# First graph layer's mix as three split products instead of one float32 product, with new step orders on all engines

## The edit

The layer 0 mix `a_mix` was one float32 product per graph (transposed weights by projection, 256 columns); it becomes three fp32r products per graph: high weights by high projection, high by low, low by high. For this the projection in PSUM is kept as a high part (ACT) and a low part (DVE, `a_keep_low`), with the two attention columns copied apart in float32, and the transposed weights as a high part (ACT) and a low part (DVE, `a_weights_low`). PE's scores of layer 0 wait for the low part of the projection, and the layer 2 projection, which writes over the weights' bank, waits for the low weights instead of the copy. The step lists of all five engines are in a new order, the boundary of a turn lies elsewhere in them, and the `spare` counts are other ones. In the diff below "..." stands for the order lines, of which only those of `spare` are shown.

```diff
--- before.py
+++ after.py
@@ -89,7 +89,7 @@
 
 FIRST_SPARE = 5
 EARLY, LATE = 4, 28
-LAST_LAG = 11
+LAST_LAG = 12
 
 
 def run_turns(body):
@@ -171,7 +171,7 @@
                 self.p = sb(f"{name}_p", [P, G, P])
                 self.sum = sb(f"{name}_sum", [P, G])
                 self.rsum = sb(f"{name}_rsum", [P, G])
-                self.p_t = sb(f"{name}_p_t", [P, G, P])
+                self.p_t = None if shared else sb(f"{name}_p_t", [P, G, P])
                 self.scored = sem(f"{name}_scored")
                 self.maxing = sem(f"{name}_maxing")
                 self.leaned = sem(f"{name}_leaned")
@@ -214,9 +214,13 @@
         xt0_s = sb("xt0_s", [P, DC, G, P])
         xt0_h = sb("xt0_h", [P, DC, G, P], F32R)
         xt0_l = sb("xt0_l", [P, DC, G, P], F32R)
-        proj0 = sb("proj0", [P, G, D + 2])
+        proj0 = sb("proj0", [P, G, 2])
+        proj0_h = sb("proj0_h", [P, G, D], F32R)
+        proj0_l = sb("proj0_l", [P, G, D], F32R)
+        p0_h = sb("p0_h", [P, G, P], F32R)
+        p0_l = sb("p0_l", [P, G, P], F32R)
         x1 = sb("x1", [P, G, D])
-        att0 = Attention("att0", SLOPE_L0, bank_a1, bank_a1[:, 0:G * P], bank_a1, proj0, D, shared=True)
+        att0 = Attention("att0", SLOPE_L0, bank_a1, bank_a1[:, 0:G * P], bank_a1, proj0, 0, shared=True)
         rsum0 = sb("rsum0", [P, G])
         norm0 = Norm("norm0", bank_a0)
 
@@ -305,6 +309,7 @@
         projected0 = sem("projected0")
         projected1 = sem("projected1")
         proj0_kept, proj1_kept = sem("proj0_kept"), sem("proj1_kept")
+        proj0_hi, proj0_lo, weights0_lo = sem("proj0_hi"), sem("proj0_lo"), sem("weights0_lo")
         gated0 = sem("gated0")
         mixed0, mixed1 = sem("mixed0"), sem("mixed1")
         summed1b = sem("summed1b")
@@ -401,20 +406,20 @@
                 sp.dma_start(unit(out, s.before), result[:, :, :]).then_inc(stored, 16)
 
             def turn(u):
...
 
             run_turns(turn)
             sp.wait_ge(stored, 16 * UNITS)
@@ -566,105 +571,101 @@
                 pool.wait_ge(vec_in, 16 * VECTORS)
 
             def turn(u):
...
 
             pool.memset(ident[:, :], 0.0).then_inc(made, 1)
             pool.memset(eps_c[:, :], EPS).then_inc(made, 1)
@@ -761,6 +762,7 @@
 
             def a_scores(s):
                 pe.wait_ge(proj0_kept, s.n)
+                pe.wait_ge(proj0_lo, s.n * G)
                 scores(s, att0)
 
             def a_turn(s):
@@ -771,8 +773,13 @@
                 if s.n > OUT_AFTER_A:
                     pe.wait_ge(norm4.summed, s.n - OUT_AFTER_A)
                 pe.wait_ge(att0.kept, s.n)
-                for b in range(G):
-                    last = product(bank_a0[:, b * D:(b + 1) * D], [(att0.p_t[:, b, :], proj0[:, b, 0:D])])
+                p_h, p_l = (lambda b: p0_h[:, b, :]), (lambda b: p0_l[:, b, :])
+                w_h, w_l = (lambda b: proj0_h[:, b, :]), (lambda b: proj0_l[:, b, :])
+                for b in range(G):
+                    product(bank_a0[:, b * D:(b + 1) * D], pairs([b], (p_h, w_h), (p_h, w_l)), opens=(b == 0), closes=False)
+                pe.wait_ge(weights0_lo, s.n)
+                for b in range(G):
+                    last = product(bank_a0[:, b * D:(b + 1) * D], pairs([b], (p_l, w_h)), adds=True, closes=(b == G - 1))
                 last.then_inc(mixed0, 1)
 
 
@@ -836,7 +843,7 @@
                     pe.wait_ge(w2_lo, 1)
                 pe.wait_ge(conv_hi, s.n * G - (G - 1 - b))
                 if b == 0:
-                    pe.wait_ge(att0.kept, min(s.n + CONV_AFTER_A, UNITS))
+                    pe.wait_ge(weights0_lo, min(s.n + CONV_AFTER_A, UNITS))
                 high = lambda k: conv_h[:, b, k[0], k[1], :]
                 product(bank_a1[:, b * D:(b + 1) * D],
                         pairs(ALL2, (high, lambda k: w2_h[:, 1 - k[1], k[0], :]),
@@ -979,7 +986,7 @@
 
             def d_ff2(s):
 
-                pe.wait_ge(proj0_kept, min(s.n + OUT_AFTER_A, UNITS))
+                pe.wait_ge(proj0_lo, min(s.n + OUT_AFTER_A, UNITS) * G - 1)
                 pe.wait_ge(relu_hi, s.n)
                 for b in range(G):
                     rows = slice(b * P, (b + 1) * P)
@@ -1002,139 +1009,150 @@
                 last.then_inc(ff2_out, 1)
 
             def turn(u):
-                u.unit(30, 6, spare, 10, bank_b0)
...
+                u.unit(1, 3, spare, 7, bank_c0, HEAD_READ)
+                u.unit(0, 3, spare, 5, bank_a0)
...
+                u.unit(1, 3, spare, 3, bank_c0, HEAD_READ)
+                u.unit(0, 3, spare, 1, bank_b0, W0_COLUMNS)
...
+                u.unit(0, 4, spare, 4, bank_c0, HEAD_READ)
...
+                u.unit(30, 6, spare, 5, bank_b0)
...
+                u.unit(0, 3, spare, 12, bank_b0, W0_COLUMNS)
...
-                u.unit(0, 3, spare, 15, bank_b0, W0_COLUMNS)
...
+                u.unit(31, 6, spare, 10, bank_b0)
...
-                u.unit(0, 2, spare, 5, bank_a1)
+                u.unit(0, 2, spare, 3, bank_a1)
...
-                u.unit(31, 6, spare, 11, bank_b0)
...
+                u.unit(31, 5, spare, 2, bank_b0)
...
+                u.unit(31, 6, spare, 7, bank_b0)
...
+                u.unit(1, 2, spare, 2, bank_c0, HEAD_READ)
+                u.unit(2, 2, spare, 3, bank_c0, HEAD_READ)
...
-                u.unit(31, 6, spare, 7, bank_b0)
...
-                u.unit(1, 2, spare, 8, bank_c0, HEAD_READ)
-                u.unit(0, 2, spare, 4, bank_a0)
...
-                u.unit(0, 3, spare, 3, bank_c0, HEAD_READ)
...
 
             pe.wait_ge(made, 6)
             spare(None, FIRST_SPARE, bank_a1)
@@ -1163,7 +1181,7 @@
 
             def keep_weights(s, att):
                 act.wait_ge(att.turned, s.n)
-                nc.scalar.copy(flat(att.p_t), att.probs).then_inc(att.kept, 1)
+                nc.scalar.copy(flat(p0_h if att is att0 else att.p_t), att.probs).then_inc(att.kept, 1)
 
             def norm_apply(s, norm, dst):
 
@@ -1185,8 +1203,10 @@
                     act.wait_ge(mixed0, s.before)
                 for b, src in enumerate((bank_a0, bank_a1)):
                     act.wait_ge(projected0, s.n * G - (G - 1 - b))
-                    last = nc.scalar.copy(proj0[:, b, :], src[:, 0:D + 2])
+                    last = nc.scalar.copy(proj0[:, b, :], src[:, D:D + 2])
                 last.then_inc(proj0_kept, 1)
+                for b, src in enumerate((bank_a0, bank_a1)):
+                    nc.scalar.copy(proj0_h[:, b, :], src[:, 0:D]).then_inc(proj0_hi, 1)
 
 
             def b_keep_x(s):
@@ -1348,145 +1368,147 @@
                 act.wait_ge(vec_in, 16 * VECTORS)
 
             def turn(u):
...
 
             act.dma_start(vector_row, vectors.rearrange("(a n) -> a n", a=1)).then_inc(vectors_in, 16)
             for k, row in enumerate(ah_rows):
@@ -1550,6 +1572,17 @@
                                                    norm.rstd[:, b:b + 1], ALU.subtract, ALU.mult)
                 last.then_inc(norm.done, 1)
 
+
+            def a_keep_low(s):
+                for b, src in enumerate((bank_a0, bank_a1)):
+                    dve.wait_ge(proj0_hi, s.n * G - (G - 1 - b))
+                    nc.vector.tensor_tensor(proj0_l[:, b, :], src[:, 0:D], proj0_h[:, b, :].bitcast(F32), ALU.subtract)\
+                        .then_inc(proj0_lo, 1)
+
+            def a_weights_low(s):
+                dve.wait_ge(att0.kept, s.n)
+                nc.vector.tensor_tensor(flat(p0_l), att0.probs, flat(p0_h).bitcast(F32), ALU.subtract)\
+                    .then_inc(weights0_lo, 1)
 
             def a_sum(s):
                 dve.wait_ge(x0_in, s.n * 16)
@@ -1755,161 +1788,169 @@
                 nc.vector.tensor_scalar(deg_b[:, :], b2_bc, degree[:, 0:1], None, ALU.mult).then_inc(adj_made, 1)
 
             def turn(u):
...
 
 
             dve.wait_ge(w0_hi, 1)
```

More of the change, by code:

```diff
@@ L403, in turn @@
             def turn(u):
-                u.at(4, load_out)
[L405 to L417, removed]
+                u.main(6, load_next_xt)
+                u.late(6, load_next_xt)
+                u.at(6, load_vectors)
+                u.at(5, load_ff)
+                u.late(7, load_next)
+                u.early(10, store)
+                u.main(11, store)
+                u.at(4, load_l2)
+                u.early(4, load_next_xt)
+                u.early(5, load_next)
+                u.at(0, load_heads)
+                u.main(6, load_next)
+                u.at(4, load_out)
+                u.late(12, store)
             run_turns(turn)
@@ L568, in turn @@
             def turn(u):
-                u.late(3, variance_eps, norm1)
+                u.early(5, c_head_low, 0)
+                u.main(5, c_elu_less, 1)
+                u.main(7, rstd, norm4)
+                u.late(7, rstd, norm4)
+                u.main(5, c_elu_less, 2)
+                u.main(6, d_relu_low)
+                u.early(5, c_elu_less, 2)
+                u.early(7, shift, norm4)
+                u.late(6, d_relu_low)
+                u.late(5, c_elu_less, 2)
+                u.early(6, d_relu_low)
```

(240 more changed lines are left out.)

547 lines of the change are left out of this document (177 added, 370 removed).

## The program it belongs to

```python
def _L0_gnn_ref(x, adj, W, a_src, a_dst):
    Wh = jnp.einsum('bnd,de->bne', x, W)
    e_src = jnp.einsum('bnd,d->bn', Wh, a_src)
    e_dst = jnp.einsum('bnd,d->bn', Wh, a_dst)
    logits = e_src[:, :, None] + e_dst[:, None, :]
    logits = jnp.where(logits >= 0, logits, NEG_SLOPE * logits)
    mask = (adj == 0)[None, :, :]
    logits = jnp.where(mask, -jnp.inf, logits)
    attn = jax.nn.softmax(logits, axis=-1)
    out = jnp.einsum('bnm,bmd->bnd', attn, Wh)      # the mix
    return out
...
x = _layernorm(x + _L0_gnn_ref(x, adj, ...))   # attention, 256 wide
x = _layernorm(x + _L1_gnn_ref(x, adj, ...))   # attention, 128 wide, concatenated with its projection
x = _layernorm(x + _L2_gnn_ref(x, adj, ...))   # graph convolution
x = _layernorm(x + _L3_gnn_ref(x, adj, ...))   # 4 attention heads, output attention, feed-forward
```

## Where the time went without the edit

| | before |
|---|---|
| median of 3 runs | 1043.72 us (1043.62 to 1045.95) |
| profiled execution's own time | 1045.97 us |
| its span in the profile | 1044.1 us |
| granted TensorE clock, mean | 0.994 |
| PE busy | 1020.7 us (98%), 8130 matmul records |
| PE weight loads busy | 1004.5 us (96%) |
| DVE busy | 761.5 us (73%) |
| ACT busy | 839.9 us (80%) |
| POOL busy | 748.9 us (72%) |
| share of PE in the chain that ended last | 94% |

### Profiler output for the unedited kernel

The page is one execution under the profiler, slowest core; times in us unless marked ns, Lnnn a source line. Parts: engine busy times, 40 slices in busy tenths (PEclk is TensorE's granted clock), DMA queues, the critical chain, the costliest instruction groups (busy, mean ns, idle before and its releaser), DMA issues.

```text
span 1044.1 us, 24672 instructions
## 1 busy us (share of the span) xinstructions
PE 1020.7 (98%) x8130; PEld 1004.5 (96%) x8130; DVE 761.5 (73%) x3193; ACT 839.9 (80%) x2540; POOL 748.9 (72%) x1011
## 2 busy tenths in 40 slices
PE   8899999999999999999999999999999999999995
PEld 6699999999999999999999999999999999999994
DVE  4876777777777777777777777777777787777543
ACT  3578888888888888888888888888888888888762
POOL 3566777777777777777777777777777777777762
PEclk8999999999999999999999999999999999999998
DMA  5200010001111101110110111110010011000000
GB/s 167 61 21 22 22 31 32 10 22 32 32 32 31 31 3 30 32 32 31 32 31 2 32 32 31 31 32 27 6 32 32 31 32 32 17 15 12 1 12 31
DMA packets 39557, 30.83 MB, mean 30 GB/s; under 512 B 2435, under 2 KB 39427, under 8 KB 39430
## 3 DMA queue, kind: packets, MB, share of 16 engines
q1 hardware_dynamic: 39136, 29.11, 9.4%
q10 hardware_dynamic: 294, 0.15, 0.1%
HBM read 20.86 MB, written 8.39 MB: 28 GB/s over the span
## 4 chain that ended last, share of the span: by engine, by line
PE 94%; DVE 3%; ACT 1%; POOL 1%; issue 1%; ACTq 0%; POOLq 0%; DVEq 0%
PE bank_c L694 28%; PE bank_d L694 25%; PE bank_a L694 20%; PE bank_b L694 7%; PE bank_c L889 3%; PE bank_c L902 3%; PE bank_a L991 1%; PE bank_b L687 1%; PE bank_d L687 1%; PE bank_b L720 1%; PE bank_d L710 1%; PE bank_d L705 1%; PE bank_b L710 1%; PE bank_a L710 1%; PE bank_b L705 1%
## 5 line engine op out<-in xcount | busy, mean ns | idle before, releaser
L498 POOL TENSOR_TENSOR h_l<-h_s,h_h 128x512 fp32r<-128x512 f32 x128 | 162.7, 1294 | 4.0 <-ACT h_h L1266 3.9
L694 PE MATMUL bank_c<-p_t,proj 128*128 128x128 f32 x1024 | 132.5, 277 | 1.5 <-ACT p_t L1254 0.8
L1664 DVE SCALAR_TENSOR_TENSOR h_s<-elu,bank_c 128x512 f32<-128x512 f32 x128 | 87.8, 686 | 59.9 <-POOL elu L519 59.8
L519 POOL TENSOR_SCALAR elu<-elu 128x512 f32<-128x512 f32 x128 | 79.7, 623 | 64.8 <-ACT elu L1259 64.8
L694 PEld LDWEIGHTS bank_c<-p_t,proj 128*128 128x128 f32 x1024 | 122.1, 191 | 2.6 <-ACT p_t L1254 1.3
L437 POOL TENSOR_TENSOR norm_rstd<-norm_var_eps,half_c 128x2 f32<-128x2 f32 x160 | 110.4, 698 | 4.1
L694 PE MATMUL bank_d<-wo_h,h_h 128*128 128x258 f32 x512 | 105.3, 287 | 0.0
L694 PE MATMUL bank_d<-wo_l,h_h 128*128 128x258 f32 x512 | 103.2, 283 | 0.0
L1248 ACT ACTIVATE p<-z,neg_max 128x128 f32<-128x128 f32 x256 | 100.4, 410 | 0.0
L1234 ACT COPY proj<-bank_c 128x344 f32<-128x344 f32 x192 | 86.1, 448 | 16.3 <-PE bank_c L694 13.9
L1549 DVE TENSOR_SCALAR x<-bank_a,norm_moments,norm_rstd 128x256 f32<-128x256 f32 x128 | 63.6, 539 | 48.6 <-POOL norm_rstd L437 48.3
(11 more groups left out here) (193 smaller groups left out, 3345.3 us busy)
## 6 DMA issues: line engine op xcount, KB each, us to landing
xt_s<-x_t_in_dram SPq DMA_DIRECT2D x64, 128.0 KB, 3.3
x<-x_in_dram SPq DMA_DIRECT2D x32, 256.0 KB, 3.0
out_dram<-result SPq DMA_DIRECT2D x32, 256.0 KB, 3.3
wh_stage<-wh_in_dram SPq DMA_DIRECT2D x4, 256.0 KB, 6.0
h_s<-wo_in_dram SPq DMA_DIRECT2D x1, 1024.0 KB, 7.8
p<-w_t_in_dram SPq DMA_DIRECT2D x1, 512.0 KB, 6.2
p_t<-ff_in_dram SPq DMA_DIRECT2D x2, 256.0 KB, 3.9
w_s<-w_in_dram SPq DMA_DIRECT2D x1, 256.0 KB, 2.7
```

The source lines that it names most:

```text
L498: pool.tensor_tensor(h_l[:, h, :, :, :], h_s[:, h, :, :, :], h_h[:, h, :, :, :].bitcast(F32), ALU.subtract).then_inc(h_lo, 1)
L519: pool.tensor_scalar(elu3[:, h % 2, :], elu3[:, h % 2, :], 1.0, -1.0, ALU.mult, ALU.add)\
L694: last = nc.tensor.matmul(dst, left, right, start=(opens and not adds and k == 0), stop=(closes and k == len(pairs) - 1))
L1664: nc.vector.scalar_tensor_tensor(h_s[:, h, :, :, :].rearrange("p c b n -> p (c b n)"), elu3[:, h % 2, :], 0.0, (bank_c0, bank_c1)[h % 2][: ...
```

## Measured

Change in run time: +0.21%.

| | before | after |
|---|---|---|
| median | 1043.7 us (1043.41 to 1045.95, 18 runs) | 1046.38 us (1044.93 to 1049.58, 18 runs) |
| ratio | | 1.0021, interval 1.0014 to 1.0028 |
| profiled execution's own time | 1045.97 us | 1046.45 us |
| its span | 1044.1 us | 1044.7 us |
| PE busy, matmul records | 1020.7 us, 8130 | 1019.3 us, 8196 |

The kernel became 0.21% slower, about 2.2 us (the ratio is that of the means; the medians lie 2.7 us apart). The execution that was profiled for the kernel before took 2.3 us more than that kernel's median; a second profile of it (own time 1043.89 us, span 1042.1 us) was taken later, and the first units are compared with that one.

The account below looks back on a forecast made before the run. The prediction took PE to bound the kernel where the change acts, and summed 1043.7 - 5.1 (PE's gain) + about 0.7 (lost in the first units) = 1039.3 us, with 1036.0 to 1044.5 us as the range.

Parts of the forecast that it names:

- What bounds the middle: From 200 to 400 us PE is busy all 200.00 us, so shortening PE's list shortens the time.
- The price of the mix: Layer 0 mix: 0.87 us becomes 0.71 us, PE gaining 0.16 us a unit, 5.1 us over 32 units.
- The other engines in the middle: DVE rises from 76% to about 80%, ACT gains well under 0.7 us a unit; nearly no waits.
- The strongest way to the other side: Low parts late in DVE's list: PE waits 0.3 us a unit, 9.6 us, 1049 us; over 0.3% slower has 0.10.
- The first units: First 50 us, PE not the limit: high part's copy and two subtractions lose about 1 us, perhaps hidden by new order.
- The end: The kernel's end has no layer 0 in it, and no change was put there.

## Afterwards

### Why the prediction was wrong

The prediction was 1039.3 us, made of 5.1 us gained by PE and 0.7 us lost in the first units; measured were 1046.38 us against 1043.7 us, ratio 1.0021 (1.0014 to 1.0028). How far PE has come is read here from the starts of the layer 0 projections, one in each unit (from one to the next is the distance of two units), in profiles whose own times lie within 0.2 us of their kernels' medians (for the kernel before that is a second profile, of an execution of 1043.89 us). Behind the 7th projection two profiles of the kernel before agree to 0.1 us, so there every kernel's profile serves.

The main cause: before the 7th projection, where PE isn't full, the changed kernel loses 4.6 us and not 0.7 us, mostly by new links between engines that PE waits for and by the clock. Behind it the cheaper mix gains 3.4 us and the new order costs 1.3 us, so that only about 2.0 us of the 4.6 us come back.

**What bounds the middle: right.** From 200 to 400 us PE is busy 199.97 of 200 us after as it was 200.00 before, and a unit is as long as PE's list.

**The price of the mix: right.** 0.87 us of float32 products were to become six fp32r products of 0.118 us, 0.71 us. The trace shows 0.71 us. Between two kernels with the same order, the old mix and the new, the distance of two units fell from 30.67 to 30.53 us, 0.14 of the 0.16 us forecast. What was too large is the count: 0.16 us times 32 units takes the gain for granted in the first units too. From the 7th projection to the end it is 3.4 us with the order held; ahead of it no gain shows. Three products are cheaper than one because one float32 product of 256 columns takes 0.43 us (0.87 us for two), 3.7 times the 0.118 us of an fp32r product. The Trainium skill, "FP8 and Floating Point Precision", section "TensorE Precision Notes", says that a true FP32 product takes four passes through the array; the trace, at 3.7, is close to that.

**The other engines in the middle: right on their load, wrong on the order.** DVE was forecast at 80% and stands at 79.7%; the low parts aren't waited for in the middle. But the prediction took the new order as neutral, with no term for it in the sum. It isn't: with the new order and the old mix a unit took 30.67 us, where the kernel before took 30.62 us. In the new order ACT runs an exponential of layer 3 ahead of the second copy of the head weights; the copy ends at 523.24 us and the head mix, whose first record starts at 523.30 us, takes 1.15 us and not 1.05 or 1.10 us for its eight records. A unit's head mix takes 3.66 us of PE's time where it took 3.62 us, which is all but the whole 0.05 us. From the 7th projection to the end that order costs 1.3 us. With only these two ACT steps exchanged the hold-up at the head mix went, but ACT stood idle for 0.50 us in front of the copy, its copy of layer 1's projection came late, a unit took 30.81 us and the kernel 1053.76 us. So at these steps the lists have 0.06 us (head mix) and 0.25 us (layer 1's scores: the copy ends at 524.04 us, they start at 524.29 us) of slack, and the price of an order can't be had from the engines' shares.

**The strongest way to the other side: it named the right parts and the wrong place.** Low parts that come late in each unit were to cost 0.3 us a unit. The changed kernel shows none of it. With the split mix put into the old order it happened, at 0.19 us a unit; that kernel took 1056.39 us, and 8.6 us of its loss also lie before the 7th projection.

**The first units: this is the step that failed.** The prediction put 0.7 us on them (about 1 us for the longer chain, less a little for the new order) and counted the gain of 0.16 us for them besides. Against the kernel before, the changed kernel's second layer 0 projection starts 3.2 us later, its fourth 4.4 us and its seventh 4.6 us. What the two traces show in it:

- New links, 2.1 us. From the end of the first projection (10.44 us before, 10.89 us after) to the scores it was 0.46 us and is 1.49 us: two small copies, two casts and two subtractions stand where two copies stood. In the second unit PE waits another 1.07 us for the low weights, whose subtraction stands behind other steps in DVE's list: the high part is there at 34.89 us and the subtraction starts at 36.28 us. The prediction counted the high part's copy and its two subtractions, about 1 us in all, and not the wait for the low weights.
- The clock, about 1.6 us. The first projection takes 2.7 us in the changed kernel and 2.1 us in the kernel before. From the start of layer 1's first projection to the second layer 0 projection it is 2.7 us and was 1.8 us; there the granted clock is 0.54 of full speed from 24 to 26 us, its lower level (1.2 GHz). In the kernel before this varies between executions: two profiles of it differ by 2.08 us at the seventh projection, with the first projection at 2.8 us in one and 2.1 us in the other. The Trainium skill, "TensorE: Matmul & The Clock Gate", section "What's actually happening", says that the hardware's watch on PE's activity isn't set anew when a kernel starts, so that the point of transition varies. That it varies, the two profiles bear out; why, no run here shows. How much of this share the change itself brings about stays open too.
- The rest, about 0.9 us, no reading here separates. Some of it may be spare products: five of them stand ahead of the transpose, which starts at 15.96 us, 0.8 us behind the exponentials (15.17 us). Without them it started at 15.41 us, but the kernel took 1045.94 us, ratio 1.0013 (1.0004 to 1.0022), within the intervals of the changed kernel's.

Three kernels' times point to the same cause. The new order with the old mix took 1046.6 us, ratio 1.0016 (1.0006 to 1.0026), 1.7 us more than the kernel before. With the split mix, but without the low parts in the first four units and with PE's work as in the changed kernel, it took 1043.82 us, ratio 0.9995 (0.9985 to 1.0005), 2.2 us less than that. With the low parts there too, which is the changed kernel, it took 2.7 us more again, give or take 1.3 us. So the low parts of four units alone cost more than the whole net change of 2.2 us, and are by these numbers the largest single part. What stays open is the sharing of the rest: each of these differences is sure to 1.3 to 1.5 us only, and the profiles of the two other kernels are of executions 1.8 and 3.1 us above their medians, so their first units can't be set beside the changed kernel's.

**The end: right.** From the 32nd layer 0 projection to the end it is 122.3 us after and 122.5 us before.

### What to carry to other kernels

A saving on the bounding engine counts only in the units in which that engine is full; in the units that fill the pipeline, count every new link from one engine to another, here two more between projection and scores and one more ahead of the mix's last products, and compare that sum with the whole saving. Where lists of steps are packed until the bounding engine never idles, price a change by the steps that stand around it and by the distance of two units with the old and the new order, not by the engines' shares. And take two profiles of the old kernel before reading a difference of 0.2%, for two executions of one kernel differed by as much.

### What the hardware showed beyond that

The view of the granted clock and the spacing of the records don't always agree early on: in the changed kernel 8 to 12 us has 1.00, yet the first projection's groups start 0.43 us apart (2 records) where 0.24 us is the spacing later. So in the first microseconds the spacing of equal records tells PE's speed better. In the profile of the new order with the old mix it is plainer still: the column reads 1.00 from 16 to 18 us, and the first mix takes 2.08 us where it takes 1.13 us in the second profile of the kernel before.

```profile
16.00:18.00 2.00, 1.97 (x8) 1.64 (x8) 0.54 (x2) 0.96 (x2) 0.00 (x0) 1.00 0.00 1
17.46 2.08 PE L691 MATMUL bank_a<-proj,att_p_t 128*128 128x256 f32 x4
```

Stretches of the changed kernel in which the column does show it:

```profile
14.00:16.00 2.00, 2.00 (x11) 2.00 (x11) 0.70 (x6) 1.23 (x6) 0.19 (x1) 0.50 0.93 327
24.00:26.00 2.00, 1.93 (x8) 1.64 (x8) 2.00 (x13) 0.83 (x2) 2.00 (x2) 0.54 0.80 220
```

In the first of them PE is busy with the spare products, in the second with layer 1's projection, which takes 1.93 us for eight records where it took 1.13 us in the second profile of the kernel before.
